# Blank rows and expert weights beside the attentions, states of all groups prepared in the first layer, and another order in a sorted tile

**Trace summary.** The page is one execution under the profiler, slowest core; times in us unless marked ns, Lnnn a source line. Parts: engine busy times, 40 slices in busy tenths (PEclk is TensorE's granted clock), DMA queues, the critical chain, the costliest instruction groups (busy, mean ns, idle before and its releaser), DMA issues. The chain is left out here.

```text
span 1223.4 us, 20282 instructions
## 1 busy us (share of the span) xinstructions
PE 1002.4 (82%) x7340; PEld 452.3 (37%) x7340; DVE 867.1 (71%) x1355; ACT 619.1 (51%) x1041; POOL 534.7 (44%) x743
## 2 busy tenths in 40 slices
PE   6785868999999998878989967999499976867773
PEld 2342432222222222233454534445254543533331
DVE  8777859999999997724588575875689468644443
ACT  6684925888888887652144223433244223313330
POOL 5500424586677665114345354442645344233330
PEclk9897977999999999889999987998799887689997
DMA  9998033656465649234000161016100111023327
GB/s 291 189 196 194 1 92 120 170 153 166 139 183 151 167 123 224 61 95 93 1 20 19 55 125 50 17 37 103 44 19 10 35 45 43 1 84 88 99 74 274
DMA packets 110439, 123.87 MB, mean 101 GB/s; under 512 B 17651, under 2 KB 85382, under 8 KB 110342
## 3 DMA queue, kind: packets, MB, share of 16 engines
q1 hardware_dynamic: 72230, 69.44, 20.8%
q0 software_dynamic: 20576, 35.18, 11.0%
q10 hardware_dynamic: 17536, 17.97, 6.9%
HBM read 75.57 MB, written 54.05 MB: 106 GB/s over the span
## 5 line engine op out<-in xcount | busy, mean ns | idle before, releaser
L745 DVE TENSOR_REDUCE maxima<-score_ps 128x2 f32<-128x1024 f32 x256 | 298.5, 1222 | 39.2 <-PE score_ps L778 38.7
L843 ACT ACTIVATE exp<-score_t_ps 128x512 f32<-128x512 f32 x512 | 278.6, 598 | 55.6 <-PE score_t_ps L796 44.8
L811 PE MATMUL mix_ps<-exp,v_t 128*32 128x256 f32 x2048 | 173.7, 412 | 11.6 <-ACT mixed L857 11.4
L1225 POOL TENSOR_TENSOR masked<-masked,max 128x512 f32<-128x512 f32 x64 | 66.5, 1040 | 132.9 <-DVE max L1321 132.9
L778 PE MATMUL score_ps<-k_stack,q_stack 48*128 48x512 f16 x512 | 103.7, 401 | 21.5 <-DMA k_stack<-pieces_dram 14.2
L796 PE MATMUL score_t_ps<-q_stack,k_stack 49*128 49x512 f16 x512 | 102.2, 395 | 4.5 <-DMA q_stack<-maxima_rows 1.4
L811 PEld LDWEIGHTS mix_ps<-exp,v_t 128*32 128x32 f32 x2048 | 57.0, 149 | 111.2 <-issue 53.1
L1861 ACT ACTIVATE silu<-bank 128x512 f32<-128x512 f32 x44 | 26.2, 596 | 118.4 <-PE bank L1597 118.4
L398 PE MATMUL nf_acc<-w_step,w_diag 128*128 128x512 bf16 (+1 forms) x270 | 63.7, 393 | 19.5 <-POOL w_diag L273 11.2
L1597 PE MATMUL bank<-z_t_hi,w1T 128*128 128x512 f16 x176 | 68.4, 388 | 12.9 <-DVE silu L1292 11.6
L85 POOL TENSOR_TENSOR ln_mean<-ln_stats 128x1 f32<-128x1 f32 x16 | 4.4, 273 | 168.8 <-DVE ln_stats L537 168.7
(11 more groups left out here) (243 smaller groups left out, 1993.6 us busy)
## 6 DMA issues: line engine op xcount, KB each, us to landing
sorted_dram<-blank_row ACTq DMA_DIRECT2D x8, 2193.0 KB, 13.7
mix_dram<-mixed SPq DMA_DIRECT2D x32, 256.0 KB, 2.3
pieces_dram<-tile_rows POOLq DMA_DIRECT2D x28, 256.0 KB, 2.7
q_stack<-pieces_dram SPq DMA_DIRECT2D x64, 96.0 KB, 2.3
k_stack<-pieces_dram SPq DMA_DIRECT2D x64, 96.0 KB, 2.3
experts<-in_e_w POOLq DMA_DIRECT2D x24, 256.0 KB, 6.4
w1T<-sorted_dram SPq DMA_DIRECT2D x39, 129.0 KB, 2.3
v_t<-in_ctx_v SPq DMA_DIRECT2D x16, 256.0 KB, 4.3
```

Of the source, the lines that this page charges most:

```text
L745: dve.tensor_reduce(both, sps[s % 2][:, :, :], AX, ALU.max).then_inc(s_used, 1)
L811: ins = pe.matmul(mix_ps[32 * j:32 * j + 2 * R, cols], vt[b % 2][:, t, :, 4 * (g % 2) + j], ex[2 * t + j % 2][:, j // 2, cols], start=(r = ...
L843: act.activation(ex[s][:, a, :], stp[u % BANKS][:, :], ACT.Exp, scale=0.25).then_inc(st_used, 1)
L1225: pool.tensor_tensor(m[:, :, :], m[:, :, :], top[u % 2][:, :].unsqueeze(2).to_broadcast([P, 4, P]), ALU.subtract).then_inc(s["shifted"], 1)
```

**Timings so far.**

| | before |
|---|---|
| median of three runs | 1224.61 us (1223.09 to 1234.16) |
| profiled execution: its own time / its span | 1225.17 us / 1223.4 us |
| TensorE busy | 1002.4 us (82%) |
| VectorE busy | 867.1 us (71%) |
| ScalarE busy | 619.1 us (51%) |
| GpSimd busy | 534.7 us (44%) |
| mean granted clock of TensorE | 0.913 |

**Reference program.**

```python
def reference(x, ctx, g_xattn, g_ffn, ...):
    # layernorm over the last axis, without parameters
    x = x + tanh(g_xattn[0]) * channel_attention(layernorm(x), ctx, ctx)   # 8 heads of 16 rows, softmax over 512 columns
    w1, w2, w3 = (nf4_roundtrip(w) for w in (weight1, weight2, weight3))   # blocks of 64, scalers quantised too
    z = layernorm(x)
    x = x + tanh(g_ffn[0]) * (silu(z @ w1.T) * (z @ w2.T)) @ w3.T
    x = x + tanh(g_xattn[1]) * causal_attention(layernorm(x), ctx, ctx)    # 16 heads of 32
    return x + tanh(g_ffn[1]) * moe(layernorm(x))

def moe(xt):
    scores = sigmoid(xt @ gate.T)
    sel = top_k(scores + expert_bias, 2)
    for each expert e, for each token that chose it:      # bf16
        row = (xt[token] * score).astype(bf16)
        out[token] += (silu(row @ w1[e].T) * (row @ w3[e].T)) @ w2[e].T
    return out + (silu(xt @ shared_w1.T) * (xt @ shared_w3.T)) @ shared_w2.T
```

**Patch.** Blank rows are written to DRAM during group 0's attention, not during the weights. The expert weights are loaded during group 2's attention, not during the channel attention; until then their space holds the first states' inputs, and groups 1 and 2 are both prepared in group 0's first feed-forward, group 3 in the expert stage of group 1. The head stacks share the space of the natural weights, and the first two are loaded at the end of the weights block. Group 0's states are turned at the end of the channel attention. ScalarE, no more VectorE, scales the routed rows. In the channel attention TensorE starts with a lead of 12 score steps that grows to 16, where it was 16 from the start. In a tile's round the output product comes after the turn and the hidden product of other tiles, and the constant part of a weight's address is taken out of the register.

```diff
@@ weights block @@
+            for g in range(2):
+                heads.load_stack(sp, g)
...
-            for i in range(CHUNKS):
-                if 1 <= i <= 8:
-                    blank_rows(i - 1)
...
@@ channel attention @@
-    ROWS_AT = 1
-    AHEAD = 16
+    ahead = lambda g: min(12 + g, 16)
+    rows_at = lambda g: 17 - ahead(g)
...
-                if b % 2 == 1 and b // 2 - 1 < 6:
-                    expert_weights(b // 2 - 1)
...
-            expert_weights(6)
-            expert_weights(7)
...
+            for t in range(tokens.TT):
+                dve.wait_ge(z_turned, t + 1)
+                quarters = z_ps(t).rearrange("p (k n) -> p k n", k=4)
+                hi, lo = (z[:, :, t * P:(t + 1) * P] for z in tokens.first_state)
+                Chain(dve, T["vector_links"]).link(dve.tensor_copy(hi, quarters))
+                dve.tensor_tensor(lo, quarters, hi, ALU.subtract)
...
+            def first_turned(t):
+                if t == 0:
+                    pe.wait_ge(s_used, G * STEP)
+                pe.wait_ge(tokens.z1_done, t + 1)
+                for k in range(4):
+                    ins = pe.transpose(z_ps(t)[:, k * P:(k + 1) * P], tokens.bufs[0][1][:, t, k * P:(k + 1) * P], T["ident32"][:, :])
+                ins.then_inc(z_turned, 1)
...
+                    if g == G - 1 and s >= STEP - tokens.TT:
+                        first_turned(s - STEP + tokens.TT)
@@ tokens block, SyncE @@
+            def load_group(g):
+                first.load_rows(sp, g, first.group_in[g % 2])
+                first.store_inverse(sp, g, sums)
+                first.load_inverse(sp, g, first.group_in[g % 2])
...
+            load_group(1)
+            first.load_sums(sp, 2, sums)
             load_v(0)
             load_k(0, 0)
             load_k(0, 1)
...
+            load_group(2)
+            first.load_sums(sp, 3, sums)
...
-                if g + 2 < GROUPS:
-                    sp.wait_ge(s["out_done"], (g + 1) * TT + TT)
-                    if g > 0:
-                        sp.wait_ge(s["res_out"], 16 + 64)
-                    first.load_rows(sp, g + 2, first.group_in)
-                    first.load_inverse(sp, g + 2, first.group_in)
...
                 if g == 0:
                     keep(g)
+
+                    sp.wait_ge(s["res_out"], 16 + 64)
+                    sp.wait_ge(s["t1_done"], TT)
+                    load_group(3)
@@ tokens block, GpSimd @@
+                    if g == GROUPS - 2 and c < E:
+                        if c == 0:
+                            pool.wait_ge(s["t1_done"], (GROUPS - 1) * TT)
+                        expert_weights(c)
@@ tokens block, VectorE @@
-                for i in range(2 * TT):
-                    t, k = divmod(i, 2)
-                    dve.tensor_scalar(routed[:, i, 0:D], Z[:, t, :], weight[:, k, t:t + 1], None, ALU.mult).then_inc(s["row_done"], 1)
...
+                n, m = (1, k - 5) if k < 8 else (2, k - 8)
+                if m >= 0:
+                    for t in ((0, 1), (2,), (3,))[m]:
+                        first.first_x(dve, n, t)
+                    for t in ((0,), (1,), (2, 3))[m]:
+                        first.bn(dve, n, t)
+                    for t in ((), (0,), (1, 2, 3))[m]:
+                        first.norm.aggregate(dve, n, t)
@@ tokens block, TensorE @@
-                    ins = pe.matmul(e_ps[j % 2][:, :], xT[j % 2][:, k, :], T["experts"][:, bass.ds(at + 512 * k, 512)], start=(k == 0), stop=(k == CT - 1))
+                    ins = pe.matmul(e_ps[j % 2][:, :], xT[j % 2][:, k, :], T["experts"][:, 512 * k:][:, bass.ds(at, 512)], start=(k == 0), stop=(k == CT - 1))
...
                 for i in range(TILES + 3):
-                    if i >= 3:
-                        tile_out(i - 3, at[i - 3])
                     if i < TILES:
                         at[i] = pe.value_load(of_tile[0:1, 0, i:i + 1], min_val=0, max_val=(E - 1) * EXPERT)
                         tile_turned(i)
                     if 1 <= i <= TILES:
                         tile_hidden(i - 1, at[i - 1])
+                    if i >= 3:
+                        tile_out(i - 3, at[i - 3])
                     if 2 <= i < TILES + 2:
                         tile_hidden_turned(i - 2)
@@ tokens block, ScalarE @@
+            def blank_rows(k):
+                if k == 0:
+                    act.wait_ge(s["const2"], 3)
+                n = SORTED_ROWS // P // 8
+                act.dma_start(dram["sorted"].rearrange("(p r) c -> p r c", p=P)[:, n * k:n * k + n, :],
+                              blank.bitcast(BF16).unsqueeze(1).to_broadcast([P, n, ROW])).then_inc(T["blank_out"], 16)
...
                 for k in range(F0):
+                    if g == 0 and k < 8:
+                        blank_rows(k)
...
+                def sorted_rows(i0, i1):
+                    for i in range(i0, i1):
+                        t, k = divmod(i, 2)
+                        act.activation(routed[:, i, 0:D], Z[:, t, :], ACT.Copy, scale=weight[:, k, t:t + 1]).then_inc(s["row_done"], 1)
```

More of the change, by code:

```diff
@@ L284, in _ @@
                 heads.split(pool, b, b, 0)
+            pool.wait_ge(t_ready, 8)
+            for i in range(2):
+                heads.minus_64(pool, i)
+            pool.wait_ge(heads.keys_ready, 2)
             heads.rsqrt(pool, 2, 0)
@@ L302, in largest @@
                 some = slice(first * PER, last * PER)
-                dve.reciprocal(inv[:, some], absmax[:, some]).then_inc(inv_ready, last - first)
+                c.link(dve.reciprocal(inv[:, some], absmax[:, some]))
             def ratio(i):
-                dve.wait_ge(inv_ready, i + 1)
                 w = blocks(wn[:, columns(i)])
@@ L486, in __init__ @@
         self.pieces = [rows[:, 6 + 2 * i:8 + 2 * i, :].bitcast(FP16).rearrange("p s (k m) -> p s k m", k=2) for i in range(2)]
+        self.space = sb("weights_then_stacks", [P, 3 * 5632], BF16)
+        stack = lambda i: self.space[:, 2 * D * i:2 * D * (i + 1)].bitcast(FP16).rearrange("p (h m) -> p h m", h=2)
+        self.qs, self.ks = [stack(2 * i) for i in range(4)], [stack(2 * i + 1) for i in range(4)]
+        self.vt = [self.space[:, 4 * D * (4 + i):4 * D * (5 + i)].bitcast(F32).rearrange("p (t n h) -> p t n h", t=4, h=8) for i in range(2)]
+        self.keys_ready = sem("keys_cleared")
         self.stats = [sb(f"ln_stats{i}", [P, 1, 6], F32) for i in range(2)]
@@ L533, in store_pieces, with minus_64, load_stack @@
                 eng.dma_start(self.dram["pieces"][par, side, :, r0:r1, :], src).then_inc(done, 16)
+    def minus_64(self, eng, i):
+        pair = struct.unpack("<f", struct.pack("<ee", -64.0, -64.0))[0]
+        flat = self.ks[i][:, :, :].rearrange("p h m -> p (h m)").bitcast(F32)
+        for a in range(2):
+            ins = eng.memset(flat[64 * a + 32:64 * a + 64, :], pair)
+        ins.then_inc(self.keys_ready, 1)
+    def load_stack(self, sp, g):
+        b, slot = g // 2, g % 4
+        self.pieces_stored(sp, b)
+        if g < 4:
+            sp.wait_ge(self.keys_ready, g + 1)
+        for side, dst in enumerate((self.qs[slot], self.ks[slot])):
+            heads_of = self.dram["pieces"][b % 2, side, 64 * (g % 2):64 * (g % 2) + 64].rearrange("(h d) r m -> h (d r) m", h=4)
+            for a in range(2):
+                sp.dma_start(dst[64 * a:64 * a + 48, :, :],
+                             heads_of[2 * a:2 * a + 2].rearrange("h k m -> k h m")).then_inc(self.stack_in[slot], 16)
     def ln_stats(self, dve, b, par, turn):
@@ L582, in channel_attention_block @@
         sem = lambda n: ctx.enter_context(nc.semaphore(n))
-        qs = [sb(f"q_stack{i}", [P, 2, D], FP16) for i in range(4)]
-        ks = [sb(f"k_stack{i}", [P, 2, D], FP16) for i in range(4)]
-        vt = [sb(f"v_t{i}", [P, 4, 2 * R, H], F32) for i in range(2)]
+        qs, ks, vt = heads.qs, heads.ks, heads.vt
         ex = [sb(f"exp{s}", [P, 2, D], F32) for s in range(STEP)]
@@ L616, in use_t @@
         def use_t(g, s, a):
-            return 17 * g + 1 + 2 * s + a + (1 if s > ROWS_AT and g < G - 1 else 0)
+            return 17 * g + 1 + 2 * s + a + (1 if s > rows_at(g) and g < G - 1 else 0)
         def use_rows(g):
[L620 to L628, removed]
+            return 17 * (g - 1) + 3 + 2 * rows_at(g - 1) if g > 0 else 0
         @block.sync
@@ L642, in load_stack @@
             def load_stack(g):
[L643 to L649, removed]
-                    sp.wait_ge(st_ready, use_t(g - 4, STEP - 1, 1) + 1)
[L651 to L655, removed]
+                if g >= 4:
+                    sp.wait_ge(st_ready, use_t(g - 4, STEP - 1, 1) + 1)
+                heads.load_stack(sp, g)
             def maxima(g):
@@ L695, in _ @@
         def _(pool):
-            for i in range(1, 4):
-                minus_64(pool, i, more_keys_ready)
-            pool.wait_ge(more_keys_ready, 3)
+            for i in range(2, 4):
+                heads.minus_64(pool, i)
+            pool.wait_ge(heads.keys_ready, 4)
             for i in range(2):
```

(129 more changed lines are left out.)

56 lines of the change are left out of this document (19 added, 37 removed).

**After the run.** Run time went down by 3.8%.

| | before | after |
|---|---|---|
| median | 1227.78 us (four runs) | 1182.12 us (1176.38 to 1187.37, four runs) |
| ratio to before | | 0.9624, 95% interval 0.9556 to 0.9691 |
| profiled execution: its own time / its span | 1225.17 / 1223.4 us | 1182.64 / 1180.8 us |
| TensorE, VectorE, ScalarE, GpSimd busy | 1002.4, 867.1, 619.1, 534.7 us | 991.0, 858.0, 630.5, 532.4 us |
| mean granted clock of TensorE | 0.913 | 0.915 |

A forecast was written before the change was run, and what follows sets the result against it. No single engine was taken to bound the whole kernel, so stages were summed: 17 + 11 + 24 + 4 + 20 + 3 - 5 = 74 us gained, so about 1150 us, range 1122 to 1184.

The forecast's parts named there:

- Blank rows and expert weights beside attentions, priced at 5 us: Attentions: blank rows and expert weights sharing queues with them were forecast to cost about 5 us against the gains.
- The way to end slower that the prediction named: First attention: blank rows starve key loads, weight issues delay softmax shifts; 90 us or more lost, about 1240 us; chance 0.02.
- Group 0 gains 4 us net, two groups' loads crowding one feed-forward: Group 0's first layer: earlier states gain only about 4 us, since two groups' loads crowd it.
- Weights 17 us from the blank rows, stacks 11 us: Weights: moving blank rows returns 17 us of VectorE's scaler waits; earlier first stacks and shorter later stack waits give 11 us.
- Groups 2 and 3, 24 us: Token groups: with normalised states ready early, TensorE goes straight into the next attention, gaining 24 us for both.
- Sorted tiles 20 us: Sorted tiles: new product order and less register work for addresses cut waits and issue, gaining 20 us.
- Row scaling on ScalarE shortens the last routing by 3 us: Last routing: scaling the routed rows on ScalarE was to shorten it by 3 us.

**Why the prediction was right in its range and wrong in two terms.**

The main cause of the outcome: three places gained 85 us of span (weights 25.9, expert stages of groups 0 and 1 28.3, sorted tiles 30.7), and two places gave 47 back, because an engine that works in order was made to stand: ScalarE in the issue of blank rows (28.3 of the 31.7 us lost in group 0's attention), VectorE behind GpSimd at a division whose data had not landed (15.1 us, in group 0's first feed-forward). The other stages together gained about 5.

- *Blank rows and expert weights beside attentions, priced at 5 us.* This is the step that failed. The prediction thought of shared queues and bandwidth, and took ScalarE's issue as free. The expert weights cost 0.8 us, but the attention beside the blank rows lost 31.7: issues that took 0.38 us in the kernel before took 6.6 to 12.6 us each from the third on, and ScalarE's tanh stood behind them (44.3 us of issue). With the same transfers issued by SyncE the attention fell from 120.1 to 91.7 us and the kernel to 1155.2 us, with the DMA engines at a share of 1.01 and 201 GB/s. With the blank rows back in the weights, and so without their traffic, the attention took 91.8 us. So the traffic cost nothing that could be measured, and the issue from ScalarE 28.4 us. The other 3.4 us are not the blank rows'. The Trainium skill, "DMA: Bandwidth & Descriptors", section "Issuing engines are not separate DMA queues", says that the time to initiate a transfer is usually small relative to the transfer itself. The kernel before agrees (0.38 us against 13.7 us to landing); the kernel after does not (up to 12.6 us, against 32.0 to landing), and here the measurement decides. The section of the Trainium skill also says that transfers run on the same 16 DMA engines whichever engine issued them. The landings agree: beside ScalarE's blank rows SyncE's key loads landed 11.7 to 13.2 us after their issue, and without them 2.9 to 3.8 us. But their issue was not held up: it took 0.37 to 0.39 us, also while ScalarE stood in its own.
- *The way to end slower that the prediction named: blank rows starve the key loads of the first attention.* The place was right, the mechanism was not. The key loads landed later, but TensorE has no wait for one in its list.
- *TensorE's own time in that attention.* It rose from 83.1 to 92.8 us at a granted clock of 0.89 instead of 1.00, while its idle time rose from 5.9 to 27.2 us; with SyncE as issuer it was 84.4 us at 0.98. So part of the 31.7 us is clock, lost with the wait.
- *Group 0 gains 4 us net, two groups' loads crowding one feed-forward.* The sign was wrong. Turning its states earlier gave 5.0 us, but preparing group 2 in the same feed-forward cost 15.1. The crowd was foreseen, and waits for these loads were named among the ways to end slower, but the size was not: GpSimd stood 10.3 us at the inverse sums, VectorE 11.7 us behind it, and both carry the feed-forward's own work. With the preparation of group 2 moved behind the hidden products the feed-forward took 66.5 us instead of 81.9, and the kernel 1167.2 us.
- *Weights 17 us from the blank rows, stacks 11 us.* The sum was right at the start of the channel attention (25.9 of 28). With the blank rows back in the weights the first score product came 14.7 us later, so that is the blank rows' share, and 11.1 us are from the rest; 5.9 of these are TensorE's wait for the first stack, which is gone from its list. But the part of the 11 us that was to come from later stacks did not: from the first score product to the end of the last mixing product the channel attention took 362.0 us before and 362.2 after, and its longest wait for a late stack was 5.4 and 6.9 us. Without the expert weights' traffic nothing got faster there.
- *Groups 2 and 3, 24 us.* Right, a little low: 16.0 and 12.3 us. TensorE's 28.4 us of waits for normalised states are gone from the list. The prediction counted group 0 among these waits, but all eight are of groups 2 and 3 (15.0 and 13.5 us), and the early preparation took all of them away. This rests on the two traces; no run put this part back alone.
- *Sorted tiles 20 us.* Right in kind, too small: 30.7 us. The output product no longer waits for the turned hidden rows (18.3 us before, 0.9 after). The prediction gave some of the rest to the simpler addresses. With the old order and the new addresses the tiles took 119.3 us, against 119.8 before and 89.1 after, so the order gives 30.2 of the 30.7, and with it all but 2.7 of the 11.8 us of issue.
- *Row scaling on ScalarE shortens the last routing by 3 us.* It did not: from the turn of group 3's rows to the first tile it took 34.4 us before and 35.3 after.

Put together, the prediction's gains held: 28 + 24 + 20 forecast against 25.9 + 28.3 + 30.7. The costs were forecast as 5 us, beside a crowding folded into group 0's 4, and measured 47. That the time still fell into the range of 1122 to 1184 us is partly luck: the tiles and groups 2 and 3 gave 15 us more than forecast, and without these the time would have been about 1197 us, by an estimate from the two sums. With the two losses undone one at a time the kernel took 1155.2 and 1167.2 us; both together were not run.

**What to carry to other kernels.**

A transfer is issued by an instruction in an engine's own stream: before moving transfers beside other work, look at how long the issue takes when the ones before it are still under way, and give it to an engine that nothing waits for. In the same way, work prepared early must stand in an in-order engine's stream behind the landing of its data, not merely where that engine has idle time. And in a loop of short dependent products, a product placed between a step and its reader can take away the wait and, with it, the issue time ahead of the next step; try the order alone before crediting simpler addresses.

**What was not expected of the hardware.**

- The issue of a 2193 KB transfer of 1032-byte rows took about 0.4 us where eight were spread over 97 us, one pair of them only 4.9 us apart. Where eight came within 60 us the first two took 0.42 and 0.38 us and the other six 6.6 to 12.6. How much may be under way before an issue stands was not measured.
- The issue stood for the engine that had issued the blank rows, and not for the other: SyncE issued a 256 KB key load in 0.37 us while ScalarE stood, and needed 10.94 us for one behind blank rows of its own.
- DMA engines at a share of 1.01 and 201 GB/s for 92 us cost the compute engines nothing that could be measured: the attention beside them took 91.7 us, and 91.8 with a share of 0.08.
- The 0.3 us of issue ahead of each turn of a sorted tile come and go with the wait before them: 11.4 us in 36 places with the old order, 2.7 us in 15 with the new, with the same register reads. Why, no run shows.
